# Fewer, larger loads on the sync queue and a copy moved from VectorE to GpSimd, in the last layer of a four-layer kernel

## The chip, the cores and the metric

The kernel runs on one core of one Trainium2 chip. It is written directly on the five engines: TensorE (PE in the profile), VectorE (DVE), ScalarE (ACT), GpSimd (POOL) and SyncE (SP). In the layer looked at here SyncE only issues DMAs, and every DMA of that layer is issued by it. The metric is the time of one execution in microseconds (us), the median of the runs shown. All times below are of the kernel before the change.

## The reference

The input x is 16 batches of 256 channels by 512 positions, with one mask row of 512 per batch. Four layers each add their result to x:

```python
x = x + _L0_cond_ref(x, cond_2048, L0_cond_Wq, L0_cond_Wo)      # attention, 8 heads
x = x + _L1_cond_ref(x, cond_2048[:, None, :])                  # causal depthwise convolution
x = x + _L2_cond_ref(cond_2048, x, L2_cond_W_ih, ...)           # GRU, 256 steps
x = x + _L3_cond_ref(x, cond_2048, L3_cond_Wq, L3_cond_Wk, L3_cond_Wv, L3_cond_b)
```

The change touches the last one alone, an attention with 16 heads of 16 channels:

```python
Q, K, V = (proj(Wq), proj(Wk), proj(Wv))
att = jnp.einsum('bhqd,bhkd->bhqk', Q, K) * (1.0 / math.sqrt(Dh)) + b[0]
att = att * m + (1.0 - m) * NEG_INF
att = jax.nn.softmax(att, axis=-1)
y = jnp.einsum('bhqk,bhkd->bhqd', att, V)
```

## The kernel before, in words

`l3_part` is a software pipeline over the 16 batches. `pipeline` calls each engine's `step(s, par)` for s from -2 to 16, the middle ones in a loop of two steps at a time. In step s the stages work on different batches: for batch s+2 the input is copied, transposed, projected to q and k, split into fp16 parts and stored in DRAM; for batch s+1 the row maxima of all scores are taken and v is made; for batch s the scores, the exponentials and the weighted sums are made; for batch s-1 the sums are divided, the layer's input is added and the result is stored. `active(s, off)` leaves out stages whose batch does not exist.

The order on each engine is written out by hand, as slots. A step has 32 slots on PE, ACT and DVE. On PE each slot holds two score matmuls (L1445), two matmuls of the maxima (L1470), and at the slots of the table `AT` one task: the transposes of the input ("xn", L1483, at slots 2 and 4), the projections (L1487, L1493), the transposes of the maxima (L1499). Odd slots also hold the weighted sums (L1458). PE waits for `xs_in` before the first "xn" task.

Four things lie around the change.

`xs`: at slot 0 of a step DVE copies one batch, 128 partitions by 1024 floats, out of `xT`, which stays in on-chip memory (L1347), and PE transposes it at slots 2 and 4.

The division and the residual: 16 heads are worked in four groups of four (`GH` = 4). Head j of a group has its 16 channels on partitions 32j to 32j+15. For each group GpSimd multiplies the sums by `rden_bc` (the reciprocal denominators, L1231) and then adds them to `out_sb` (the layer's input, L1234); this pair is `finish`. Both operands come from DRAM. `load_rden` (L1093) loads one row of 512 floats per head, repeated on 16 partitions, as four DMAs per group. `load_x3` (L1103) loads 16 rows per head, also as four DMAs per group. `store_out` (L1112) stores four times 16 rows per group. The two buffers of `rden_bc` and of `out_sb` are shared by groups 0 and 2, and 1 and 3.

The maxima: GpSimd splits the 8 rows of negative maxima of a half batch into three fp16 parts with four operations in a row (`split_max`, L1219 to L1225), SP stores them (L1065), waits for the store, and loads them into the score operand `stack` (L1071).

The stack: q and k parts are stored in DRAM by `store_parts` (L1085, three DMAs each, once GpSimd has made the rest part, L1239) and come back as the matmul operand by `load_stack` (L1054 and L1057, six DMAs per half).

All of it is one queue on SP, in program order, so that a wait on one DMA holds up every later one. In a steady step this order is: mask row, denominators of group 3, their read-back, maxima of the second half, reciprocals to DRAM, `load_rden` of groups 0 and 1, `load_x3` of groups 0 and 1, the layer's input to DRAM (L1148), denominators of group 0, `store_out` 0, `load_rden` 2, `store_out` 1, `load_rden` 3, q parts, denominators 1, maxima of the first half, k parts, first half of the stack, `load_x3` of groups 2 and 3, denominators 2, `store_out` 2 and 3, second half of the stack. GpSimd's order in a steady step is: `split_max` of the second half, `finish` 0 and 1, rest part of q, `split_max` of the first half, rest part of k, `finish` 2 and 3.

Before the pipeline starts, GpSimd sets constants: two memsets of the whole stack (L1202), then small ones, then all of `out_sb` (L1210) and all of `rden_bc` (L1212), because only half of their partitions are ever loaded. SP waits for these two before its first step.

Of the kernel before, what the change touches and what calls it, by code (L numbers as in the profile page):

```python
# [28 lines left out]
P = 128  # L29
# [8 lines left out]
QW = 32  # L38
# [911 lines left out]
def l3_part(nc, g):  # L950
# [24 lines left out]
    with ExitStack() as ctx:  # L975
# [67 lines left out]
        def _(sp):  # L1043
# [16 lines left out]
            def store_max_rows(half, made, read):  # L1060

                wait(sp, mp_done, made)

                wait(sp, mrow_loaded[half], read)
                sp.dma_start(g.mrow_dram[half].rearrange("p h n -> h p n"), max_parts[:, :, :]).then_inc(mrow_stored, 16)  # L1065

            def load_max_rows(par, half, stored):

                wait(sp, mrow_stored, stored)
                for hf in range(2):  # L1070
                    sp.dma_start(stack[HALF * hf + KMAX:HALF * hf + KALL, par, 1, HH // 2 * half:HH // 2 * half + HH // 2, :],  # L1071
                                 g.mrow_dram[half].rearrange("p (h f) n -> f p h n", f=2)[hf])\
                      .then_inc(mrow_loaded[half], 16)
# [14 lines left out]
            def load_rden(grp, count):  # L1088

                wait(sp, scaled, count)  # L1090
                for j in range(GH):
                    h = GH * grp + j
                    sp.dma_start(rden_bc[QW * j:QW * j + D3, grp % 2, :], g.rden_dram[h:h + 1, :].broadcast_to([D3, T]))\  # L1093
                      .then_inc(rden_loaded[grp % 2], 16)

            def load_x3(s, grp, stored, count):

                wait(sp, x3_stored, stored)

                wait(sp, out_stored[grp % 2], count)  # L1100
                for j in range(GH):
                    h = GH * grp + j
                    sp.dma_start(out_sb[QW * j:QW * j + D3, grp % 2, :],  # L1103
                                 g.x3_dram[bass.ds(s, 1), h * D3:h * D3 + D3, :].rearrange("o r n -> (o r) n"))\
                      .then_inc(x3_loaded[grp % 2], 16)
# [14 lines left out]
            def step(s, par):  # L1120
# [10 lines left out]
                if active(s, 0):  # L1131
                    store_max_rows(1, n(2, 2), n(32, 0))
                    load_max_rows(par, 1, n(32, 32))
                if active(s, -1):
                    wait(sp, recip_done, n(1, 0))

                    for r in rden_loaded:
                        wait(sp, r, n(128, -128))
# [25 lines left out]
                if active(s, 1):  # L1164
                    store_max_rows(0, n(2, 3), n(32, 32))
                if active(s, 2):
                    store_parts(0, k_stored, n(2, 6))
                if active(s, 1):
                    load_max_rows(1 - par, 0, n(32, 48))
                if active(s, 2):  # L1170
# [22 lines left out]
            sp.wait_ge(v_const, 2)  # L1193
            sp.wait_ge(zeros_set, 2)
# [5 lines left out]
        def _(pool):  # L1200
# [8 lines left out]

            pool.memset(out_sb[:, :, :], 0.0).then_inc(v_const, 1)  # L1210
            pool.wait_ge(v_const, 2)
            pool.memset(rden_bc[:, :, :], 1.0).then_inc(zeros_set, 1)  # L1212
            pool.wait_ge(zeros_set, 2)
# [13 lines left out]
            def finish(s, par, grp):  # L1227

                wait(pool, rden_loaded[grp % 2], 16 * GH * (2 * s + grp // 2 + 1))
# [3 lines left out]
                wait(pool, x3_loaded[grp % 2], 16 * GH * (2 * s + grp // 2 + 1))  # L1233
# [7 lines left out]
            def step(s, par):  # L1241
                if active(s, 0):
                    split_max(2 * s + 1, "mtb", s + 1)
# [12 lines left out]

            pipeline(pool, step, LAST + 1)
# [73 lines left out]
        def _(dve):  # L1331
# [10 lines left out]
            def step(s, par):  # L1342
                for slot in range(SLOTS):
                    if slot == 0 and active(s, 2):

                        wait(dve, ready["xn"], 2 * (s + 2))
                        dve.tensor_copy(xs[:, :, :], g.xT[:, :, bass.ds(s + 2, 1), :].rearrange("p k o t -> p k (o t)")).then_inc(xs_in, 1)  # L1347
# [231 lines left out]
```

## Time and profile before

| what | value |
|---|---|
| median of 3 runs | 2962.73 us (2962.36 to 2963.24) |
| the profiled execution's own time | 2962.36 us |
| its span in the profile | 2960.5 us |
| PE busy | 2666.3 us (90%) |
| DVE busy | 1987.3 us (67%) |
| ACT busy | 1242.2 us (42%) |
| POOL busy | 626.2 us (21%) |
| queue q1 (all of SP's DMAs) | 116444 packets, 124.11 MB, 16.4% of 16 engines |

The span is what the profiler records of the program; the execution's own time is 1.9 us longer and is what the runs measure. Busy times of the engines overlap, and they say nothing of one stage. The last layer starts at about 1982 us, so two thirds of the table belong to the layers before it. In the timeline, "SPq" is a DMA's issue on SyncE, not the transfer, and the bracket behind an instruction gives the time for which its engine stood idle before it and what ended that.

### The profile page before, as it was taken

To read this page: it belongs to the slowest core of one execution; us is meant where nothing else is said; L and a number is where in the kernel's file an instruction comes from. 1 tells how busy PE (TensorE), PEld (TensorE's weight loads), DVE (VectorE), ACT (ScalarE), POOL (GpSimd) and SP (SyncE) were. 2 spreads that over 40 slices of the span, in tenths; PEclk is the share of its full clock that TensorE was granted. 3 is DMA by queue.
4 is the path that set the end of the run, shared out by engine and by line. 5 is a ranking of instruction groups with operands and counts; after the bars stand their busy time and mean duration, and the time that the engine had idled before them with its cause. 6 is when DMAs were issued, how large, how long until landed. Compare 5 with 4: busy or idle time off the path is not lost. (4 is left out here: it accounts for less than half of the span.)

```text
span 2960.5 us, 116462 instructions
## 1 busy us (share of the span) xinstructions
PE 2666.3 (90%) x48668; PEld 1508.7 (51%) x48668; DVE 1987.3 (67%) x3770; ACT 1242.2 (42%) x1939; POOL 626.2 (21%) x721
## 2 busy tenths in 40 slices
PE   6999999999769999999999999974899999999984
PEld 2233333333368888888888888961222222222220
DVE  4555555555668777777777777455877777777770
ACT  1444444444311111111111111111687777777875
POOL 0000000000011121212222221133234443443342
PEclk7999999999989999999999999986999999999997
DMA  1311101101100000000000000003434434444432
GB/s 42 111 32 46 51 26 51 47 29 41 30 14 0 0 0 1 0 0 0 1 0 1 0 0 0 0 2 77 94 87 120 108 99 117 99 109 107 101 89 48
DMA packets 120018, 131.74 MB, mean 44 GB/s; under 512 B 30478, under 2 KB 83632, under 8 KB 119900
## 3 DMA queue, kind: packets, MB, share of 16 engines
q1 hardware_dynamic: 116444, 124.11, 16.4%
q10 hardware_dynamic: 3456, 6.29, 0.7%
q8 instruction: 45, 0.74, 0.1%
q14 instruction: 73, 0.60, 0.1%
HBM read 85.92 MB, written 44.40 MB: 44 GB/s over the span
## 5 line engine op out<-in xcount | busy, mean ns | idle before, releaser
L839 PE MATMUL exp_ps<-region,gru_hT 128*16 128x128 f32 x16384 | 498.4, 274 | 54.7 <-DVE gru_hT L922 44.3
L1367 DVE TENSOR_REDUCE x<-exp_ps 128x2 f32<-128x1024 f32 x352 | 427.0, 1222 | 121.2 <-PE exp_ps L1470 120.7
L839 PEld LDWEIGHTS exp_ps<-region,gru_hT 128*16 128x16 f32 x16384 | 428.4, 103 | 122.3 <-DVE gru_hT L922 122.3
L1309 ACT ACTIVATE region<-exp_ps,x 128x1024 f32<-128x1024 f32 x336 | 370.0, 1108 | 88.5 <-PE exp_ps L1445 88.5
L539 DVE TENSOR_REDUCE l_maxes<-exp_ps 128x2 f32<-128x1024 f32 x176 | 215.3, 1225 | 223.3 <-PE exp_ps L605 221.1
L864 ACT ACTIVATE gru_r<-exp_ps 128x128 f32<-128x128 f32 x256 | 71.0, 277 | 624.4 <-PE exp_ps L839 624.4
L770 POOL TENSOR_TENSOR xT<-xT,gru_hT 128x64 f32 (+1 forms) x256 | 133.4, 521 | 913.1 <-DVE gru_hT L922 895.8
L891 DVE SCALAR_TENSOR_TENSOR xT<-x,condT,xT (+1 forms) x420 | 318.3, 801 | 0.0
L824 PE MATMUL exp_ps<-region,gru_x_st 128*32 128x128 f32 x8192 | 286.0, 274 | 0.0
L1458 PE MATMUL bank<-region,x 128*17 128x512 f32 x2048 | 269.5, 598 | 8.7 <-ACT region L1309 5.3
L839 PE MATMUL bank<-region,gru_hT 128*16 128x128 f32 (+1 forms) x8192 | 270.5, 273 | 0.0
L447 ACT ACTIVATE l_probs<-exp_ps 128x1024 f32<-128x1024 f32 x160 | 163.8, 1023 | 206.8 <-PE exp_ps L611 206.8
L839 PEld LDWEIGHTS bank<-region,gru_hT 128*16 128x16 f32 (+1 forms) x8192 | 227.2, 104 | 0.0
L824 PEld LDWEIGHTS exp_ps<-region,gru_x_st 128*32 128x32 f32 x8192 | 226.0, 110 | 0.1
L1367 DVE TENSOR_REDUCE x<-bank 128x2 f32<-128x1024 f32 x160 | 194.8, 1217 | 32.1 <-PE bank L1470 31.1
L1309 ACT ACTIVATE region<-bank,x 128x1024 f32<-128x1024 f32 x176 | 195.4, 1110 | 41.2 <-PE bank L1445 40.4
L868 ACT ACTIVATE gru_n<-bank 128x128 f32<-128x128 f32 x256 | 71.0, 277 | 334.1 <-DVE bank L911 334.1
L605 PE MATMUL exp_ps<-l_kq 32*128 32x512 f32 x704 | 205.8, 672 | 5.6 <-DVE l_maxes L539 4.8
L1470 PE MATMUL exp_ps<-region 52*128 52x512 f16 x704 | 137.0, 387 | 57.1 <-DVE x L1367 23.1
L907 DVE TENSOR_TENSOR gru_m<-exp_ps,gru_r 128x128 f32<-128x128 f32 x256 | 74.3, 290 | 154.6 <-PE exp_ps L839 145.9
L611 PE MATMUL exp_ps<-l_kq 32*128 32x512 f32 x640 | 174.0, 620 | 0.0
L1487 PE MATMUL bank<-x 128*128 128x512 f32 x256 | 149.6, 671 | 13.7 <-ACT l_neg_max L1266 10.3
(167 smaller groups left out, 3879.1 us busy)
## 6 DMA issues: line engine op xcount, KB each, us to landing
region<-key_query_scratch SPq DMA_DIRECT2D x128, 192.0 KB
key_query_scratch<-x SPq DMA_DIRECT2D x48, 256.0 KB, 2.4
key_query_scratch<-region SPq DMA_DIRECT2D x48, 256.0 KB, 2.5
l_xin<-in_x SPq DMA_DIRECT2D x16, 512.0 KB, 4.3
l_rden<-rden_scratch SPq DMA_DIRECT2D x128, 64.0 KB, 2.0
l_xres<-in_x SPq DMA_DIRECT2D x16, 512.0 KB, 3.7
x_scratch<-x SPq DMA_DIRECT2D x16, 512.0 KB, 2.8
l_rden<-rden_scratch SPq DMA_DIRECT2D x256, 32.0 KB, 1.8
```

The source lines that it names most:

```text
L447: act.activation(probs[:, 2 * (seg % 2) + hp, :, :], tasks.bank_of("st", slot)[:, :, :], ACT.Exp, scale=scale)\
L539: dve.tensor_reduce(maxes[:, half, qt, 2 * hp:2 * hp + 2], tasks.bank_of("max", slot)[:, :, :], AX_X, ALU.max)\
L605: last = pe.matmul(tasks.bank(at["max"])[:, i, :], kq[rows, 1 - par, half, qt * P:qt * P + P], kq[rows, 1 - par, half, :], start=True, sto ...
L611: last = pe.matmul(tasks.bank(at["st"])[:, i, :], kq[rows, par, grp, kt * P:kt * P + P], kq[rows, par, grp, :], start=False, stop=True)
L824: last = pe.matmul(out[QW * j:QW * j + QW, 0:P], x_st[:, par, k, :, :], group_of(wi[:, k, gate, :], j), start=False, stop=True, skip_group ...
L839: last = pe.matmul(out[QW * j:QW * j + rows, cols], hT[:, p, k, state], group_of(wh[:, k, gate, :], j), start=False, stop=True, skip_group ...
L891: dve.scalar_tensor_tensor(out=acc, in0=src, scalar=g.condT[:, tt, tap:tap + 1], in1=more, op0=ALU.mult, op1=ALU.add).then_inc(conv_done, 1)
L1309: act.activation(probs[:, 2 * (seg % 2) + hp, :, :], pairs[ring.place[2 * slot]][:, :, :], ACT.Exp, scale=factors[:, 2:3])\
L1367: dve.tensor_reduce(maxes[:, half, qt, head % HH:head % HH + 2], pairs[ring.place[2 * slot + 1]][:, :, :], AX_X, ALU.max).then_inc(taken[" ...
L1458: last = pe.matmul(o_ps[QW * j:QW * j + VW, :], v_sb[:, par, kt, GH * grp + j, :], probs[:, 2 * (seg % 2) + j // 2, j % 2, :], start=(kt = ...
L1470: last = pe.matmul(pairs[ring.place[2 * slot + 1]][:, hf, :], stack[rows, 1 - par, 1, h, qt * P:qt * P + P], stack[rows, 1 - par, 0, h, :] ...
L1487: last = pe.matmul(out, w_sb[:, "qk".index(kind), part, idx * P:idx * P + P], xn[:, par, part, :], start=(part == 0), stop=(part == CC - 1))
```

## The change

It has five parts. The one copy of `xs` goes from DVE's slot 0 to the head of GpSimd's step. `load_rden` becomes one DMA per group, to all 128 partitions, each head's row repeated 32 times. `load_x3` becomes two DMAs per group: one of overlapping windows, three times 32 rows to partitions 0 to 95, and one of 16 rows for the fourth head. `store_max_rows` and `load_max_rows` become one function, so that for the first half of the maxima the wait and the load now stand ahead of the k parts. The memset of `rden_bc` goes, that of `out_sb` shrinks to the last 32 partitions, and SP no longer waits for either.

```diff
-            def store_max_rows(half, made, read):
+            def store_max_rows(par, half, made, read, stored):
                 wait(sp, mp_done, made)
                 wait(sp, mrow_loaded[half], read)
                 sp.dma_start(g.mrow_dram[half].rearrange("p h n -> h p n"), max_parts[:, :, :]).then_inc(mrow_stored, 16)
-            def load_max_rows(par, half, stored):
                 wait(sp, mrow_stored, stored)
                 for hf in range(2):
...
             def load_rden(grp, count):
                 wait(sp, scaled, count)
-                for j in range(GH):
-                    h = GH * grp + j
-                    sp.dma_start(rden_bc[QW * j:QW * j + D3, grp % 2, :], g.rden_dram[h:h + 1, :].broadcast_to([D3, T]))\
-                      .then_inc(rden_loaded[grp % 2], 16)
+                sp.dma_start(rden_bc[:, grp % 2, :], g.rden_dram[GH * grp:GH * grp + GH, :]
+                             .rearrange("j (o n) -> j o n", o=1).broadcast_to([GH, QW, T])).then_inc(rden_loaded[grp % 2], 16)
 
             def load_x3(s, grp, stored, count):
                 wait(sp, x3_stored, stored)
                 wait(sp, out_stored[grp % 2], count)
-                for j in range(GH):
-                    h = GH * grp + j
-                    sp.dma_start(out_sb[QW * j:QW * j + D3, grp % 2, :],
-                                 g.x3_dram[bass.ds(s, 1), h * D3:h * D3 + D3, :].rearrange("o r n -> (o r) n"))\
-                      .then_inc(x3_loaded[grp % 2], 16)
+                rows = g.x3_dram[bass.ds(s, 1), GH * D3 * grp:GH * D3 * (grp + 1), :].rearrange("o r n -> (o r) n")
+                windows = bass.AP(tensor=rows.tensor, offset=rows.offset, ap=[[D3 * T, GH - 1], [T, QW], [1, T]])
+                sp.dma_start(out_sb[0:QW * (GH - 1), grp % 2, :], windows).then_inc(x3_loaded[grp % 2], 16)
+                sp.dma_start(out_sb[QW * (GH - 1):QW * (GH - 1) + D3, grp % 2, :], rows[D3 * (GH - 1):D3 * GH, :])\
+                  .then_inc(x3_loaded[grp % 2], 16)
...
                 if active(s, 1):
-                    store_max_rows(0, n(2, 3), n(32, 32))
+                    store_max_rows(1 - par, 0, n(2, 3), n(32, 32), n(32, 48))
                 if active(s, 2):
                     store_parts(0, k_stored, n(2, 6))
-                if active(s, 1):
-                    load_max_rows(1 - par, 0, n(32, 48))
-                if active(s, 2):
...
-            sp.wait_ge(v_const, 2)
-            sp.wait_ge(zeros_set, 2)
             pipeline(sp, step, LAST + 1)
...
-            pool.memset(out_sb[:, :, :], 0.0).then_inc(v_const, 1)
-            pool.wait_ge(v_const, 2)
-            pool.memset(rden_bc[:, :, :], 1.0).then_inc(zeros_set, 1)
-            pool.wait_ge(zeros_set, 2)
+            pool.memset(out_sb[QW * (GH - 1):P, :, :], 0.0).then_inc(v_const, 1)
...
             def step(s, par):
+                if active(s, 2):
+                    wait(pool, ready["xn"], 2 * (s + 2))
+                    b = s + 2
+                    if not isinstance(s, int):
+                        b = pool.snap(pool.to_reg(s + 2))
+                    pool.tensor_copy(xs[:, :, :], g.xT[:, :, bass.ds(b, 1), :].rearrange("p k o t -> p k (o t)")).then_inc(xs_in, 1)
                 if active(s, 0):
                     split_max(2 * s + 1, "mtb", s + 1)
...
+            pool.wait_ge(v_const, 2)
             pipeline(pool, step, LAST + 1)
...
                 for slot in range(SLOTS):
-                    if slot == 0 and active(s, 2):
-                        wait(dve, ready["xn"], 2 * (s + 2))
-                        dve.tensor_copy(xs[:, :, :], g.xT[:, :, bass.ds(s + 2, 1), :].rearrange("p k o t -> p k (o t)")).then_inc(xs_in, 1)
```

The counts on which GpSimd waits in `finish` follow the number of DMAs (16 per group instead of 64 for the denominators, 32 instead of 64 for the input).

What SP issues after the reciprocals have gone to DRAM (L1139 before, L1134 after) in step 1, before the change:

```order
L1139 DMA rden_scratch<-x 128x64
L1093 DMA l_rden<-rden_scratch 16x512 x8
L1103 DMA l_out<-x_scratch 16x512 x8
L1148 DMA x_scratch<-x 128x2x512
L1078 DMA den_scratch<-x 4x512
L1112 DMA out<-l_out 16x512 x4
L1093 DMA l_rden<-rden_scratch 16x512 x4
```

And after it (`load_rden` is L1088 there, `load_x3` L1099 and L1100, the store of the input L1143, `store_out` L1108):

```order
L1134 DMA rden_scratch<-x 128x64
L1088 DMA l_rden<-rden_scratch 128x1x512 x2
L1099 DMA l_out<-x_scratch 96x1x512
L1100 DMA l_out<-x_scratch 16x512
L1099 DMA l_out<-x_scratch 96x1x512
L1100 DMA l_out<-x_scratch 16x512
L1143 DMA x_scratch<-x 128x2x512
L1075 DMA den_scratch<-x 4x512
L1108 DMA out<-l_out 16x512 x4
L1088 DMA l_rden<-rden_scratch 128x1x512
```

Sixteen issues have become six between the reciprocals and the input's store; the rows of 2 KB that they write have become more (two times 128 and two times 112, in place of two times 64 and two times 64).

Around the first half of the maxima SP had, in the same step:

```order
L1065 DMA max_scratch<-x 8x3x512
L1085 DMA key_query_scratch<-region 128x2x512 x3
L1071 DMA region<-max_scratch 3x4x512 x2
L1054 DMA region<-key_query_scratch 48x4x512 x2
L1057 DMA region<-mask_bias_rows 4x4x512
```

and has now:

```order
L1065 DMA max_scratch<-x 8x3x512
L1068 DMA region<-max_scratch 3x4x512 x2
L1082 DMA key_query_scratch<-region 128x2x512 x3
L1054 DMA region<-key_query_scratch 48x4x512 x2
L1057 DMA region<-mask_bias_rows 4x4x512
```

The load of the maxima, which waits for its store, has moved ahead of the k parts.

On GpSimd, from the end of step 1 into the loop, after the change (`finish` is L1217 and L1220, `split_max` begins with L1205, the copy is L1234):

```order
L1217 TENSOR_TENSOR x<-x,l_rden 128x512
L1220 TENSOR_TENSOR l_out<-l_out,x 128x512
L74 UNCONDITIONAL_BRANCH
L74 ISA
L1233 ISA
L1234 ISA x2
L1234 COPY x<-xT 128x1024
L49 REGISTER_ALU
L49 ISA
L1205 TENSOR_TENSOR x<-l_neg_max,x 8x512
```

The copy stands behind `finish` of the last group of the step before and ahead of `split_max`. Before the change nothing stood between those two.

## Rows read from the trace of the kernel before

**Rows 1.** Windows view of one steady step, columns by engine, clock, DMA share, GB/s

```profile
2463.80:2517.71 53.91, 49.32 (x306) 14.00 (x304) 41.51 (x37) 42.76 (x46) 22.26 (x19) 1.00 0.46 107
```

**Rows 2.** Timeline around that step's start: start us, us, engine, line [idle before, releaser]

```profile
2463.80 1.19 DVE L1347 COPY x<-xT 128x1024 f32 x1
2464.52 1.42 POOL L1234 TENSOR_TENSOR l_out<-l_out,x 128x512 f32<-128x512 f32 x1
...
2467.04 0.10 PEld L1445 LDWEIGHTS exp_ps<-region 55*128 55x128 f16 x2 [0.85 <-DVE x L1367]
...
2468.45 0.65 PE L1483 MATMUL bank<-ident,x 128*128 128x128 f32 x4 [0.80 <-ACT l_neg_max L1266]
```

**Rows 3.** Timeline of SP's DMA issues in that step

```profile
2467.76 0.85 SPq L1054 DMA_DIRECT2D region<-key_query_scratch  x2
...
2476.08 0.29 SPq L1065 DMA_DIRECT2D max_scratch<-x  x1
2477.70 1.52 SPq L1071 DMA_DIRECT2D region<-max_scratch  x2
2479.33 0.34 SPq L1139 DMA_DIRECT2D rden_scratch<-x  x1
2481.62 3.58 SPq L1093 DMA_DIRECT2D l_rden<-rden_scratch  x8
...
2504.33 1.41 SPq L1085 DMA_DIRECT2D key_query_scratch<-region  x3
...
2508.07 0.83 SPq L1054 DMA_DIRECT2D region<-key_query_scratch  x2
```

**Rows 4.** Timeline of GpSimd in that step

```profile
2490.99 1.09 POOL L1234 TENSOR_TENSOR l_out<-l_out,x 128x512 f32<-128x512 f32 x1
...
2495.53 1.25 POOL L1219 TENSOR_TENSOR x<-l_neg_max,x 8x512 f16<-8x512 f32 x1 [1.36 <-ACT l_neg_max L1266]
...
2499.32 1.15 POOL L1225 TENSOR_TENSOR x<-l_neg_max,x 8x512 f16<-8x512 f32 x1
2502.17 2.13 POOL L1239 TENSOR_TENSOR region<-region 128x1024 f16<-128x1024 f32 x1 [1.70 <-ACT region L1276]
```

**Rows 5.** DMA view, 2902.9 to 2903.4 us: the first maxima load (L1071) alone

```profile
DMA packets 15, 0.01 MB, mean 25 GB/s; under 512 B 3, under 2 KB 15, under 8 KB 15
```

**Rows 6.** DMA view, 2935.8 to 2936.3 us: the first load of L1093 alone

```profile
DMA packets 32, 0.03 MB, mean 66 GB/s; under 512 B 16, under 2 KB 16, under 8 KB 32
...
q1 hardware_dynamic: 32, 0.03, 19.9%
```

**Rows 7.** DMA view, 2019.2 to 2020.6 us: the store of the layer's input (L1148)

```profile
q1 hardware_dynamic: 247, 0.48, 87.5%
```

**Rows 8.** DMA view, 2938.5 to 2942.9 us: eight loads of L1103

```profile
DMA packets 300, 0.30 MB, mean 68 GB/s; under 512 B 154, under 2 KB 154, under 8 KB 300
...
q1 hardware_dynamic: 300, 0.30, 29.3%
```

**Rows 9.** Landing times of L1093, source view

```profile
DMA to landing us min/median/max: 1.7/1.8/3.4
```

**Rows 10.** DMA view, 2508 to 2516 us in 40 slices: share of 16 engines in tenths

```profile
DMA  0100056799999999999999999999999771544600
```

**Rows 11.** Timeline of SP and GpSimd in the last two steps

```profile
2904.74 3.90 SPq L1093 DMA_DIRECT2D l_rden<-rden_scratch  x8
...
2929.39 0.50 SPq L1078 DMA_DIRECT2D den_scratch<-x  x1
...
2934.99 1.24 SPq L1093 DMA_DIRECT2D l_rden<-rden_scratch  x3
...
2956.02 1.09 POOL L1234 TENSOR_TENSOR l_out<-l_out,x 128x512 f32<-128x512 f32 x1
```

**Rows 12.** Source views of L1212 and L1347: count, ns min/median/max, first and last start

```profile
L1212 POOL MEMSET l_rden<- x1: 1110/1110/1110, 2012.8 to 2012.8; 128x1024 f32 x1
...
L1347 DVE COPY x<-xT x16: 682/1260/1577, 2013.7 to 2787.4; 128x1024 f32 x12, 128x1024 f32<-128x1024 f32 x4
```

More of the change, by code:

```diff
@@ L1131, in step @@
                 if active(s, 0):
-                    store_max_rows(1, n(2, 2), n(32, 0))
-                    load_max_rows(par, 1, n(32, 32))
+                    store_max_rows(par, 1, n(2, 2), n(32, 0), n(32, 32))
                 if active(s, -1):
@@ L1137, in step @@
                     for r in rden_loaded:
-                        wait(sp, r, n(128, -128))
+                        wait(sp, r, n(32, -32))
                     sp.dma_start(g.rden_dram.rearrange("h (a n) -> (h a) n", n=DEN), den_c[:, :]).then_inc(rden_stored, 16)
@@ L1227, in finish @@
             def finish(s, par, grp):
-                wait(pool, rden_loaded[grp % 2], 16 * GH * (2 * s + grp // 2 + 1))
+                wait(pool, rden_loaded[grp % 2], 16 * (2 * s + grp // 2 + 1))
                 wait(pool, o_taken, 4 * s + grp + 1)
@@ L1232, in finish @@
                 wait(pool, weighted, 4 * s + grp + 1)
-                wait(pool, x3_loaded[grp % 2], 16 * GH * (2 * s + grp // 2 + 1))
+                wait(pool, x3_loaded[grp % 2], 32 * (2 * s + grp // 2 + 1))
                 pool.tensor_tensor(out_sb[:, grp % 2, :], out_sb[:, grp % 2, :], o_sb[:, par, grp, :], ALU.add).then_inc(scaled, 1)
```

## The prediction

> **What bounds the kernel now.** I read the windows view first, then the timeline around a step's start, then SyncE's and GpSimd's own timelines, and last the DMA view of short stretches in which one transfer runs alone. A steady step takes 53.91 us, of which PE is busy 49.32, at the full granted clock [rows 1]. DVE is busy 41.51, GpSimd 22.26. So PE sets the pace, and the change takes nothing off PE. It can gain only where PE waits for something it makes earlier, and lose where it makes PE wait. At the step's start PE's first transpose of the new batch (L1483) begins at 2468.45, released by ACT [rows 2]; `xs` has been ready since 2464.99.
>
> Behind PE runs a second, serial chain: SP's queue, the transfers and GpSimd. It goes once round per step and has little slack. Its only waits for the rest of the machine on the way from `load_rden` to the stack load are 1.36 us ahead of `split_max` and 1.70 us ahead of the rest part of k [rows 4]. Whether the change lengthens this chain decides the case.
>
> **DVE's copy goes away.** It takes 1.19 us here, 0.68 to 1.58 over all 16 [rows 2, 12]. The reduce behind it starts half a microsecond later than its matmul allows, and the bank it frees is taken by L1445 at 2467.04, where the 0.85 us is the weight load's ordinary place behind a busy PE [rows 2]. I cost it at nothing. If I am wrong the most it can give is 12 steps by 1.19, 14 us; nothing in the rows excludes a small part of that, and I take none. GpSimd's add beside the copy takes 1.42 instead of 1.09 [rows 2, 4], so GpSimd gets 0.3 us back.
>
> **GpSimd's copy comes.** GpSimd ends its last `finish` at 2465.94 and the copy is needed at 2468.45 [rows 2], a margin of 2.5 us. The trace has no such copy. The nearest row below is a memset of the same shape, 1.11 [rows 12]; above, a two-input operation of the same size, 2.13 [rows 4]. I take 1.1, the size's one-stream row; both ends fit in the margin. This cover lasts only while `finish` does not get later. The Trainium skill, "GPSIMD Engine Reference", section "Performance versus the Vector engine", puts a tight one-input loop at 1.8 cycles an element at best; that is about 1.5 us as an estimate for 1024 elements, and would add 0.4 us once.
>
> **Before the pipeline.** The memset of `rden_bc` starts at 2012.8 and takes 1.11; the first DVE copy starts at 2013.7 [rows 12]. GpSimd can now begin its copy at 2012.8 instead: a gain of 0.5 us with a copy of 1.1, a loss of 0.6 with 2.13. I take -0.5.
>
> **The loads.** How a transfer is spread is to be seen in the small packets that close it. The first maxima load has 3 partitions outermost at its destination: it came as 12 packets of 1 KB and 3 small ones [rows 5]. A load of 16 rows came as 16 of 2 KB and 16 small ones [rows 6]. I read a small packet as the end of one engine's share: three engines worked in the first, sixteen in the second. In the new `load_rden` the source has 4 heads outermost, and in the new windows load 3 windows. If the source side limits as the destination side did, the first runs on 4 engines with 32 packets of 2 KB each, the second on 3 engines with 32 each, where before every engine had one packet per DMA. (The Trainium skill, "DMA: Bandwidth & Descriptors", section "Why a DMA increments its semaphore by 16 and not by 1", says that the outermost sizes of both sides decide, by the largest number up to 16 that divides both, and that from SP the lowest-numbered engines are taken. Rows 5 agree for one side; no row shows which engines are taken.)
>
> Price of a 2 KB packet: 19.9% of 16 engines over 0.5 us is 1.59 us for 16 packets and their small ones, 0.099 each [rows 6]; I take 0.09 without the small one. From below, 87.5% of 16 over 1.4 us for 0.48 MB (234 packets) is 0.084 [rows 7]; from above, 29.3% of 16 over 4.4 us for the 146 packets over 512 B is 0.14 [rows 8]. A load of one packet per engine lands after 1.8 us [rows 9].
>
> **The chain of the new kernel, with no wait for PE in it,** from one `load_rden` to that of the next step, if all these loads share the same first three engines:
> - two loads of reciprocals and two groups of the input queue 32+32+33+33 packets on the first engine: 1.8 + 129 x 0.09 = 13.4 us; the add of group 1 1.09: 14.5. Before: 2481.62 to 2492.08, 10.5 [rows 3, 4].
> - rest part of q 2.13, `split_max` from 2495.53 to 2500.47, 4.94 [rows 4]: 21.6.
> - maxima to DRAM, 1.62 until the load; the load 1.63; k parts until the stack load 3.74 [rows 3]: 28.6. Here the moved wait counts. In step with PE it would be free: the maxima are out at 2500.5, landed 1.6 later, loaded at 2503.8, and the k parts wait for GpSimd until 2504.30 anyway [rows 4].
> - the stack's packets fill all engines until 6.0 us after its issue (the nines end at slice 31 of 40) [rows 10]; then groups 2 and 3 of the input, 64 x 0.09 = 5.8, and 0.3 to land: 40.7; the add of group 3 1.09: 41.8. Its issues are 8 fewer, but the engines, not SP, are late here.
> - from the end of `finish` to the second half of the stack 1.82 (2465.94 to 2467.76), from there to the next `load_rden` 13.86 [rows 2, 3]: 57.4 us.
>
> That is 3.5 us more than 53.91, and PE is tied to it by the copy, which now stands behind `finish` 3. So the chain, not PE, sets the step. First late copy (step 2): `load_rden` at 17.8 after the step's start, 41.8 to the end of `finish`, copy and hand-over 1.2: 60.8, needed at 53.9 + 4.65 = 58.6, a stall of 2.2. The copies of steps 3 to 13 follow at 3.5 each: 38.5. Together 40.7.
>
> **The end.** Nothing covers the last two rounds. Round 15 runs from 2904.74 to the denominators' store at 2929.39, 24.6 us [rows 11]. New: group 0's input lands at 1.8 + 96 x 0.09 = 10.4; its add, four stores, the add of group 1 and four stores bring SP to 16.3; the third and fourth `load_rden` follow these, the fourth ends at 20.9; groups 2 and 3 of the input end at 26.7, the add at 27.8, the last stores are issued by 29.6. +5.0. Round 16 from 2934.99 to the end of `finish` at 2957.11 is 22.1 [rows 11], new 27.8: +5.7. Together +10.7.
>
> **Sum**, against the profiled execution's own 2962.36: + 40.7 + 10.7 - 0.5 = 3013.3, and 0.4 more for the median of the runs (2962.73), 3013.7; I say 3013. With 0.084 a packet the step grows by 2.3 instead of 3.5 (193 packets of the chain): about +34, 2997. With 0.105, halfway between a quiet packet and the burst, about +90, 3053.
>
> **Rivals.**
> - *The new loads use all sixteen engines* (15%). For it: fewer issues of 0.45 us each (3.58 for eight) [rows 3] is 20 issues less per step. Against it: rows 5. Then the round never bounds, steps stay at 53.91, and the ends shrink: round 16 to 15.6 (loads landed after 2.4 and 4.0, six POOL operations and eight stores), -6.5; round 15 by 1.5 only, as ACT's sums release it; -0.5 ahead: 2954.
> - *Few engines, but other ones for each load, so that they do not queue behind each other, or several packets under way at once* (10%). A load then takes 4.6 us, group 1 is done after 9.0 instead of 10.5, the chain keeps its slack, the ends gain 2.9 and 1.5: 2958. Counted with it, a spread load and a GpSimd copy of over 2.5 us, 3%, which would give the gain back.
> - *As forecast, but each packet at the burst's 0.14* (6%). The chain is 9.7 us longer still: 11.9 + 11 x 13.2 + some 33 at the ends, about 3150.
> - *The queue lengthens but a later wait is met first, the first half of the stack at slot 0 of the next step* (5%): the same chain length, the stall shown on L1470 instead of L1483; 3000 to 3020.
>
> **Chances.** The forecast itself holds 61%, with 2997 to 3053 as its own range. A measurement here can tell about 0.2%, 5.9 us, from no change. Faster by more: 15% and a point for a gain on DVE that I cost at nothing, 0.16. Within 0.2%: 0.13. Slower: 61 + 6 + 5, with rounding 0.71. The range of 8 in 10 leaves out the sixteen-engine case below and the burst above: 2957 to 3055.
>
> **What would show each step.** `load_rden` alone with 4 small closing packets, the windows load with 3; landings near 4.6 us or more where `load_rden` had 1.8; the group 1 add ending over 13 us after the first `load_rden`; steps of 57 us in the middle of the layer; PE's L1483 waiting for GpSimd's copy; the last round ending 31 us after its first `load_rden` where it took 25.5; queue q1 moving some 15 MB more (per step 16 heads by 16 rows and 4 groups by 48 rows of 2 KB more, 0.9 MB). The forecast is wrong if sixteen small packets close these loads, or if steps stay at 53.9.

## The result, and the profile after

The changed kernel takes 3044.63 us (median of 4 runs, 3042.71 to 3047.30) where the kernel before took 2962.98 on the same chip: a ratio of 1.0273, 95% interval 1.0256 to 1.0289, about 82 us slower. Forecast were 3013 and slower; the direction holds and the time is inside the range (2957 to 3055), but the cost came out 82 where I had summed 51. The profiled execution has a span of 3041.0 us, 80.5 more than before.

The page of the changed kernel first: the row of busy times, SP's queue, and the chain that ended last (shares of the span, by engine). The last line is the same chain on the page of the kernel before.

```profile
PE 2689.0 (88%) x48668; PEld 1509.0 (50%) x48668; DVE 1971.6 (65%) x3754; ACT 1245.7 (41%) x1939; POOL 635.5 (21%) x736
...
q1 hardware_dynamic: 116892, 138.77, 16.5%
...
DMA 14%; SPq 8%; POOL 5%; PE 3%; issue 2%; DVE 1%; ACT 1%; POOLq 0%; ACTq 0%
...
PE 21%; DVE 4%; ACT 3%; issue 2%; SPq 1%; DMA 1%; POOL 1%; ACTq 0%; DVEq 0%; POOLq 0%
```

The queue moves 14.7 MB more than before, as summed, and its share of sixteen engines is unchanged: nothing on the page looks full. But the chain that ended last now runs through transfers, SP and GpSimd, and PE has 3% of the span in it where it had 21%. The windows view of one step in mid-layer, to be laid beside [rows 1]:

```profile
2557.69:2616.91 59.22, 50.60 (x305) 14.29 (x305) 40.50 (x35) 43.01 (x46) 23.07 (x20) 0.96 0.42 113
```

59.22 us in place of 53.91, with nearly the same busy time on every engine. Where the step's chain goes is in SP's timeline (compare [rows 3]):

```profile
2571.75 1.19 SPq L1088 DMA_DIRECT2D l_rden<-rden_scratch  x2
...
2593.56 0.29 SPq L1065 DMA_DIRECT2D max_scratch<-x  x1
2597.16 1.55 SPq L1068 DMA_DIRECT2D region<-max_scratch  x2
...
2602.54 0.82 SPq L1054 DMA_DIRECT2D region<-key_query_scratch  x2
...
2617.77 0.85 SPq L1054 DMA_DIRECT2D region<-key_query_scratch  x2
...
2630.84 1.20 SPq L1088 DMA_DIRECT2D l_rden<-rden_scratch  x2
```

and in GpSimd's and PE's (compare [rows 2, 4]):

```profile
2577.05 1.09 POOL L1217 TENSOR_TENSOR x<-x,l_rden 128x512 f32<-128x512 f32 x1 [14.53 <-DMA l_rden<-rden_scratch]
2582.26 1.09 POOL L1220 TENSOR_TENSOR l_out<-l_out,x 128x512 f32<-128x512 f32 x1 [4.11 <-DMA l_out<-x_scratch]
...
2585.46 1.09 POOL L1220 TENSOR_TENSOR l_out<-l_out,x 128x512 f32<-128x512 f32 x1 [1.07 <-DMA l_out<-x_scratch]
...
2614.78 1.09 POOL L1220 TENSOR_TENSOR l_out<-l_out,x 128x512 f32<-128x512 f32 x1 [0.49 <-DMA l_out<-x_scratch]
2615.82 1.04 POOL L1234 COPY x<-xT 128x1024 f32 x1
...
2616.91 1.12 PE L1473 MATMUL bank<-ident,x 128*128 128x128 f32 x4 [4.31 <-POOL x L1234]
```

PE's first transpose stands 4.31 us behind GpSimd's copy, and the copy stands behind a `finish` whose loads come late. After such a stop PE gets less clock. The step of the windows view above begins behind one of 4.16 us, and this is the same view of the 4.7 us around its start (granted clock third from the end):

```profile
2557.00:2561.70 4.70, 4.01 (x20) 1.11 (x20) 1.23 (x1) 1.60 (x2) 4.46 (x5) 0.64 0.58 121
```

0.64 is a mean between the two levels, 1.2 and 2.4 GHz, and PE is busy 1.3 us longer in the step than before the change. That is not what lengthens the step: from this round's load of reciprocals to the next, every wait of GpSimd (14.53, 4.11, 1.07, 15.48 and 0.49 us) ends with a transfer and none with PE or ACT.

The DMA view shows why the loads come late, in two quiet stretches of the last round: 3010.8 to 3012.8 us, where the reciprocals' loads run alone, and 3016 to 3018 us, where the windows load does.

```profile
DMA packets 96, 0.20 MB, mean 98 GB/s; under 512 B 0, under 2 KB 0, under 8 KB 96
...
q1 hardware_dynamic: 96, 0.20, 25.5%
...
DMA packets 66, 0.13 MB, mean 67 GB/s; under 512 B 1, under 2 KB 1, under 8 KB 66
...
q1 hardware_dynamic: 66, 0.13, 18.6%
```

25.5% of sixteen engines is 4.1 engines, 18.6% is 3.0; a packet takes 2 us x 4.08 / 96 = 0.085 and 2 us x 2.98 / 66 = 0.090 us. That is as many engines as heads stand outermost in the one load's source, four, and windows in the other's, three.

The 80.5 us by place, with a round counted from one store of the reciprocals to the next: the first one comes 2.3 earlier than before; the first 13 rounds take 772.6 instead of 701.8 (59.4 against 54.0 each), +70.9; the next one 47.2 against 47.0, +0.3; the last one 35.8 against 30.4, +5.4; from there to the end 33.3 against 27.0, +6.3.

### The profile page after: what moved, and what is told of

The parts are those of the page before. It is cut to its first block and busy times, and to the rows that moved or that the text cites. A ratio compares the mean times of both kernels' runs of the same rounds, so it can differ in the third digit from the quotient of the medians.

```text
span 3041.0 us, 116061 instructions
## 1 busy us (share of the span) xinstructions
PE 2689.0 (88%) x48668; PEld 1509.0 (50%) x48668; DVE 1971.6 (65%) x3754; ACT 1245.7 (41%) x1939; POOL 635.5 (21%) x736
## 5 line engine op out<-in xcount | busy, mean ns | idle before, releaser
L1448 PE MATMUL bank<-region,x 128*17 128x512 f32 x2048 | 282.0, 624 | 8.7 <-ACT region L1303 5.3
L1477 PE MATMUL bank<-x 128*128 128x512 f32 x256 | 148.3, 665 | 13.7 <-ACT l_neg_max L1260 10.3
```

The source lines that it names most:

```text
L1448: last = pe.matmul(o_ps[QW * j:QW * j + VW, :], v_sb[:, par, kt, GH * grp + j, :], probs[:, 2 * (seg % 2) + j // 2, j % 2, :], start=(kt = ...
L1477: last = pe.matmul(out, w_sb[:, "qk".index(kind), part, idx * P:idx * P + P], xn[:, par, part, :], start=(part == 0), stop=(part == CC - 1))
```

## The experiments

Twelve kernels ran. Each time below is a ratio to the kernel before on the same chip, whose median was 2958 to 2960 us there; 0.1% is 3 us.

**1. The same rows and bytes, on sixteen engines.** From the changed kernel:

```diff
-                sp.dma_start(rden_bc[:, grp % 2, :], g.rden_dram[GH * grp:GH * grp + GH, :]
-                             .rearrange("j (o n) -> j o n", o=1).broadcast_to([GH, QW, T])).then_inc(rden_loaded[grp % 2], 16)
+                for j in range(GH):
+                    h = GH * grp + j
+                    sp.dma_start(rden_bc[QW * j:QW * j + QW, grp % 2, :], g.rden_dram[h:h + 1, :].broadcast_to([QW, T]))\
+                      .then_inc(rden_loaded[grp % 2], 16)
...
-                windows = bass.AP(tensor=rows.tensor, offset=rows.offset, ap=[[D3 * T, GH - 1], [T, QW], [1, T]])
-                sp.dma_start(out_sb[0:QW * (GH - 1), grp % 2, :], windows).then_inc(x3_loaded[grp % 2], 16)
+                windows = [bass.AP(tensor=rows.tensor, offset=rows.offset + D3 * T * j, ap=[[T, QW], [1, T]]) for j in range(GH - 1)]
+                for j in range(GH - 1):
+                    sp.dma_start(out_sb[QW * j:QW * j + QW, grp % 2, :], windows[j]).then_inc(x3_loaded[grp % 2], 16)
```

> The changed kernel, but every load of reciprocals as four DMAs of 32 rows and every windows load as three DMAs of 32 rows: the same rows and bytes, spread over sixteen engines. Theory A (the few engines are what costs): a load has 2 packets per engine, SP's issues are again as in the kernel before, the ring from one load of reciprocals to the next fits in 53.9 us, and the time is 2955 to 2968 us. Theory B (the bytes: 14.7 MB more cost, however spread): it stays near 3040 us. Theory C (the copy behind the last finish, or the maxima's load ahead of the k parts, is what costs): near 3040 us as well, as both stay in.

Measured: 0.9999, interval 0.9990 to 1.0009, 2959.28 us. Its queue's row and, from SP's timeline, the maxima's store and their load:

```profile
q1 hardware_dynamic: 123612, 138.79, 17.7%
```

```profile
2601.00 0.30 SPq L1065 DMA_DIRECT2D max_scratch<-x  x1
2602.64 1.54 SPq L1068 DMA_DIRECT2D region<-max_scratch  x2
```

The same 138.8 MB as after, the same copy on GpSimd, the same order of the maxima, and the whole loss is gone. Theories B and C fall: without the few engines nothing is lost. (How much of the loss they cause alone, and how much only together with the new place of the maxima's load, is the matter of experiments 2 and 3.) The maxima's store lands in 1.64 us here and in 3.60 in the changed kernel. What stands ahead of it there is to be seen in the DMA view of 2594.6 to 2596.4 us, between the two:

```profile
DMA packets 185, 0.17 MB, mean 97 GB/s; under 512 B 18, under 2 KB 182, under 8 KB 185
...
q1 hardware_dynamic: 185, 0.17, 28.4%
```

28.4% of sixteen is 4.5 engines. Nearly all of these packets are under 2 KB, so they are no longer the reciprocals' rows: they are the q parts, stored behind the third and fourth loads of reciprocals, of which these few engines still have their share to move, and then the maxima.

**2. The maxima's load back behind the k parts**, from the changed kernel.

```diff
                 if active(s, 1):
-                    store_max_rows(1 - par, 0, n(2, 3), n(32, 32), n(32, 48))
+                    store_max_rows(0, n(2, 3), n(32, 32))
                 if active(s, 2):
                     store_parts(0, k_stored, n(2, 6))
+                if active(s, 1):
+                    load_max_rows(1 - par, 0, n(32, 48))
```

> The changed kernel, but the load of the first half's maxima again behind the k parts. Theory A: SP no longer stands 3.6 us behind the maxima's store; the k parts go out when GpSimd has the rest part (24.1 us after the first load of reciprocals), the stack load at about 27.9 in place of 30.8. Each step is up to 2.9 us shorter: 3010 us, between 3005 and 3025. Theory B (the place of that load is hidden): 3044 us.

Measured: 1.0152 (1.0133 to 1.0171), 3003.41 us. SP's timeline:

```profile
2567.60 0.29 SPq L1065 DMA_DIRECT2D max_scratch<-x  x1
2569.69 1.41 SPq L1085 DMA_DIRECT2D key_query_scratch<-region  x3
2571.14 1.56 SPq L1071 DMA_DIRECT2D region<-max_scratch  x2
2573.44 0.83 SPq L1054 DMA_DIRECT2D region<-key_query_scratch  x2
```

From the maxima's store to the stack's load it takes 5.84 us where the changed kernel takes 8.98, and steps are 56.6 us on average. Theory A: 2.8 us a step, 36 us in all.

**3. The same order on the kernel before**, where it is the only edit.

```diff
-                    store_max_rows(0, n(2, 3), n(32, 32))
+                    store_max_rows(1 - par, 0, n(2, 3), n(32, 32), n(32, 48))
                 if active(s, 2):
                     store_parts(0, k_stored, n(2, 6))
-                if active(s, 1):
-                    load_max_rows(1 - par, 0, n(32, 48))
```

> The kernel before with the maxima's load of the first half ahead of the k parts, nothing else. Theory A: while PE sets the pace, SP's wait of 1.6 us for the store lies beside the 3.7 us that pass until GpSimd has the k parts; no change, 2958 to 2966 us. Theory B (the wait costs on its own what undoing it gave in the changed kernel, 38 us): 3000 us.

Measured: 1.0015 (1.0006 to 1.0024), 2962.55 us. Some 4 us, against 36 in the changed kernel. One edit has two prices: where PE sets the step it lies beside GpSimd's wait, where the chain sets it, it is on the path. The 4 us were not expected, and I did not trace them.

**4. The copy on VectorE again**, and out of GpSimd's step, from the changed kernel.

```diff
                 for slot in range(SLOTS):
+                    if slot == 0 and active(s, 2):
+                        wait(dve, ready["xn"], 2 * (s + 2))
+                        dve.tensor_copy(xs[:, :, :], g.xT[:, :, bass.ds(s + 2, 1), :].rearrange("p k o t -> p k (o t)")).then_inc(xs_in, 1)
```

> The changed kernel, but the copy of xs again on VectorE at slot 0. Theory A: the loads are as long as they were, but PE no longer waits at its first transposes for GpSimd's last finish; what is left is the first half of the stack (17.8 + 30.8 + 6.0 = 54.6 us after a step's start) and GpSimd's own ring (4.9 + 5.5 + 43.9 = 54.3): steps of about 54.5 to 55.5, and 11 us at the end, 2980 to 2995 us. Theory B (the copy's place only shows a wait that would be met anyway): 3035 to 3045 us.

Measured: 1.0292 (1.0274 to 1.0311), no faster than the changed kernel; my theory A missed by 50 us. PE's and VectorE's timelines show what took the copy's place:

```profile
2623.68 0.55 DVE L1345 RECIPROCAL x<-x 128x64 f32<-128x64 f32 x1 [5.05 <-DMA x<-den_scratch]
...
2625.37 0.39 PE L1432 MATMUL bank<-region 55*128 55x512 f16 x2 [3.90 <-DVE x L1354]
```

Group 3's denominators are stored at the head of the next step, so on SP's queue they stand behind the last `finish` and the second half of the stack. VectorE takes its reciprocal in a fixed place of its order and stops there for 5.05 us; PE then waits 3.90 for a reduce behind it. SP's next load of reciprocals comes 59.42 us after the last one, as with the copy. So PE has two ties to the ring, and cutting one leaves the ring as it is. (No run cuts both.)

**5. Each load of reciprocals as two DMAs of two heads**, from the changed kernel.

```diff
-                sp.dma_start(rden_bc[:, grp % 2, :], g.rden_dram[GH * grp:GH * grp + GH, :]
-                             .rearrange("j (o n) -> j o n", o=1).broadcast_to([GH, QW, T])).then_inc(rden_loaded[grp % 2], 16)
+                for a in range(0, GH, 2):
+                    sp.dma_start(rden_bc[QW * a:QW * a + 2 * QW, grp % 2, :], g.rden_dram[GH * grp + a:GH * grp + a + 2, :]
+                                 .rearrange("j (o n) -> j o n", o=1).broadcast_to([2, QW, T])).then_inc(rden_loaded[grp % 2], 16)
```

> The changed kernel, but each load of reciprocals as two DMAs of two heads, the same 128 rows. Theory A (a DMA takes as many engines as divide both outermost sizes, and always the same first ones): both DMAs go to the same two engines with 64 packets each, 5.2 us a group in place of 2.6. The ring grows by some 8 to 10 us a step and the ends by some 15: about 3160 us, between 3130 and 3190. Theory B (each DMA takes other engines in turn): four engines with 32 packets as before, 3040 to 3050 us.

Measured: 1.0880 (1.0862 to 1.0898), 3220.24 us, slower than either theory had it. SP's timeline, the maxima and the turn of the loop:

```profile
2607.40 0.54 SPq L1065 DMA_DIRECT2D max_scratch<-x  x1
2614.36 1.54 SPq L1068 DMA_DIRECT2D region<-max_scratch  x2
...
2637.76 0.29 SPq L1057 DMA_DIRECT2D region<-mask_bias_rows  x1
2645.53 0.38 SPq L1122 DMA_DIRECT2D x<-in_cond  x1
```

The store of the maxima now lands after 6.96 us: 1.64, 3.60 and 6.96 with sixteen, four and two engines under the load ahead of it. (The Trainium skill, "DMA: Bandwidth & Descriptors", section "Why a DMA increments its semaphore by 16 and not by 1": the largest number up to 16 that divides both outermost sizes, from SP always the lowest-numbered engines. By that, both DMAs go to the same two; this run agrees, as the view below has 2.1 engines busy. That they are the lowest-numbered no run here shows.) The DMA view of 2609.5 to 2612.5 us, while the store waits:

```profile
DMA packets 100, 0.15 MB, mean 50 GB/s; under 512 B 4, under 2 KB 50, under 8 KB 100
...
q1 hardware_dynamic: 100, 0.15, 13.2%
```

Steps grow by 9.5 us, from 59.3 to 68.8, as Theory A had it, and the last rounds and the end by 29 in all, where it had some 15. The rest, 27 us, is something else: every second step, where SP's loop turns, takes 74.2 instead of 68.8. At the turn shown SP issues nothing for 7.5 us (2638.05 to 2645.53), 2.0 in the changed kernel.

**6. The new load of reciprocals alone**, on the kernel before.

```diff
-                for j in range(GH):
-                    h = GH * grp + j
-                    sp.dma_start(rden_bc[QW * j:QW * j + D3, grp % 2, :], g.rden_dram[h:h + 1, :].broadcast_to([D3, T]))\
-                      .then_inc(rden_loaded[grp % 2], 16)
+                sp.dma_start(rden_bc[:, grp % 2, :], g.rden_dram[GH * grp:GH * grp + GH, :]
+                             .rearrange("j (o n) -> j o n", o=1).broadcast_to([GH, QW, T])).then_inc(rden_loaded[grp % 2], 16)
```

> The kernel before with the new load of reciprocals alone (four engines, 32 packets each). Theory A (a ring through SP, the transfers and GpSimd that had about 3.1 us of slack and now takes 59.3 us): the input's 16-row loads issue while the reciprocals drain, group 1 is done after about 10.7 us where it was 10.5, and the maxima's store, late or not, holds nothing up, since its load stands behind the k parts. The ring stays within its slack: 2960 to 2968 us. Theory B (each load costs its own share of the 82 us, by its packets): near 3000 us.

Measured: 1.0136 (1.0120 to 1.0153), 2997.07 us, 40 us that Theory A had at nothing. The steps alternate, 56.3 and 59.5 us, and the long ones hold the turn of SP's loop again. SP's timeline, then VectorE's, then the windows view (us, PE's busy time first, granted clock third from the end), and the DMA view of 2537 to 2543 us:

```profile
2534.92 0.29 SPq L1057 DMA_DIRECT2D region<-mask_bias_rows  x1
2543.19 0.39 SPq L1123 DMA_DIRECT2D x<-in_cond  x1
...
2547.80 0.55 DVE L1356 RECIPROCAL x<-x 128x64 f32<-128x64 f32 x1 [6.33 <-DMA x<-den_scratch]
```

```profile
2544.00:2547.50 3.50, 0.30 (x4) 0.00 (x0) 0.00 (x0) 1.07 (x2) 0.00 (x0) 1.00 0.37 90
2547.50:2551.00 3.50, 1.51 (x5) 0.69 (x6) 3.19 (x4) 0.86 (x1) 0.00 (x0) 0.73 0.10 20
2551.00:2555.00 4.00, 4.00 (x14) 0.29 (x12) 2.02 (x2) 1.36 (x2) 0.00 (x0) 0.50 0.13 44
```

```profile
q1 hardware_dynamic: 193, 0.17, 22.6%
q14 instruction: 3, 0.02, 1.8%
```

SP stands still for 8.0 us (2535.21 to 2543.19). Its earlier transfers have drained by about 2539, and after that nothing moves but two of the three packets of the instruction queue (q14). VectorE stops for 6.33 us at the reciprocal, PE is idle for most of 3.5 us and then gets half its clock (1.2 of 2.4 GHz) for 4 us more, so that the following step is late too. In the two steps ahead of the loop (55.4 and 54.2; 55.9 and 53.8 before) nothing is lost, so there the ring fits, as Theory A said. Inside the loop the run does not tell the ring's cost from that of the stops. The time is the one that Theory B named, but 27 of its 40 us lie in the five long steps alone (59.5 us or nearly, against 54.0), which a cost by packets does not explain. This run moves 97 instruction packets, experiment 5 too; the kernel before has 73, the changed one 71, and neither has these gaps. I read the stop as SP fetching its loop anew, which no run shows. What brings it about stays open too: both programs issue fewer DMAs in that loop than the kernel before, but the changed kernel issues fewer still and does not stop.

**7. The new loads of the input alone**, on the kernel before.

```diff
+                windows = bass.AP(tensor=rows.tensor, offset=rows.offset, ap=[[D3 * T, GH - 1], [T, QW], [1, T]])
+                sp.dma_start(out_sb[0:QW * (GH - 1), grp % 2, :], windows).then_inc(x3_loaded[grp % 2], 16)
+                sp.dma_start(out_sb[QW * (GH - 1):QW * (GH - 1) + D3, grp % 2, :], rows[D3 * (GH - 1):D3 * GH, :])\
+                  .then_inc(x3_loaded[grp % 2], 16)
```

(in place of the four loads of 16 rows)

> The kernel before with the new loads of the layer's input alone (three engines, 32 packets each, and one of 16 rows). Theory A: the windows are issued after eight loads of reciprocals (3.6 us), group 1 is done after about 12.0 us (before 10.5), and after the stack's load the last groups come 1.5 us later too: 3.0 us more against 3.1 us of slack, so steps of 53.9 to 54.5 and some 2 us in each of the last two rounds: 2964 to 2975 us. Theory B (own share of the 82 us): near 3000 us.

Measured: 1.0125 (1.0109 to 1.0140), 2995.92 us, 37 in place of 5 to 15. There are no gaps here (72 instruction packets): steps are 55.7 us on average, which makes 23 us, and the two last rounds and the end are some 13 longer together, where Theory A had 4 and the whole change has 12. The time is again the one that Theory B named; experiment 8 tests its reason. GpSimd's and VectorE's timelines:

```profile
2513.92 2.13 POOL L1240 TENSOR_TENSOR region<-region 128x1024 f16<-128x1024 f32 x1 [0.75 <-ACT region L1277]
...
2544.34 0.55 DVE L1359 RECIPROCAL x<-x 128x64 f32<-128x64 f32 x1 [1.53 <-DMA x<-den_scratch]
```

GpSimd still waits 0.75 us for ACT before the k parts, so the first part of the chain has slack left. Yet VectorE now waits 1.5 to 3.6 us a step for the denominators. The slack of [rows 4], 1.36 + 1.70, lies ahead of the k parts only. Behind them, over the stack, the last `finish`, the denominators and the reciprocal, there was none: in the kernel before, VectorE already waits 0.2 to 0.9 us at that place in ten steps.

**8. Group 3's denominators stored ahead of the stack's second half**, on the kernel of experiment 7, on the changed kernel, and on the kernel before.

```diff
-                    store_den(1 - par, 3, n(4, 0))
                     wait(sp, den_stored, n(64, 0))
...
+                if active(s, 0):
+                    store_den(par, 3, n(4, 4))
                 if active(s, 2):
                     wait(sp, st_ready, n(32, 32))
```

> The kernel with the new loads of the input alone, and the store of group 3's denominators moved from the head of the next step to ahead of the second half of the stack. Theory A (the ring has two arcs; the 3.1 us of slack lie on the first, from the reciprocals' load to the k parts, and none on the second, from the stack's first half over the last finish and group 3's denominators to VectorE's reciprocal, which stalls 2 to 3 us a step there): the move takes 2.5 us out of the second arc, the stalls go, steps return to 53.9, and what stays are the ends: 2996 falls to 2966, between 2960 and 2975 us. Theory B (the new loads cost by themselves, wherever the denominators are stored): 2993 to 2999 us.

> The changed kernel with the same move of group 3's denominators. Theory A: the whole ring of 59.3 us sets the step and gets 2.5 us shorter, 13 times: 3044 falls by 33 to 3011, between 3003 and 3020 us. Theory B (PE's tie to GpSimd's copy behind the last finish sets the step, which the denominators do not touch): 3040 to 3047 us.

> The kernel before with the same move. Theory A: VectorE waits 0.2 to 0.9 us at each reciprocal, 5 us in all, and 6 us in the last step but one; that goes where PE follows it: 3 to 8 us faster, 2950 to 2956 us against 2958 to 2960. Theory B (PE hides those waits): no change within 0.1%.

Measured: on the kernel of experiment 7 1.0060 (1.0044 to 1.0075), so 19 us of its 37 back; on the changed kernel 1.0246 (1.0230 to 1.0261), 8 us back; on the kernel before 1.0001 (0.9992 to 1.0010). The first gives back 19 of the 30 us of Theory A, which is too much for Theory B: steps fall from 55.7 to 54.5 us, but VectorE still waits 1.4 to 2.3 us in each, so the second part of the chain is shorter and not yet short enough. The second gives back 8 of 33, which lies between the two theories' ranges, and its interval meets that of the changed kernel (1.0256 to 1.0289); PE still waits 3.87 us for GpSimd's copy. SP's timeline of the changed kernel with the move:

```profile
2616.27 0.87 SPq L1054 DMA_DIRECT2D region<-key_query_scratch  x2
...
2621.85 0.30 SPq L1065 DMA_DIRECT2D max_scratch<-x  x1
2624.17 1.54 SPq L1068 DMA_DIRECT2D region<-max_scratch  x2
2625.82 0.34 SPq L1133 DMA_DIRECT2D rden_scratch<-x  x1
2627.45 1.20 SPq L1088 DMA_DIRECT2D l_rden<-rden_scratch  x2
```

From the end of the last `finish` (2613.78) to the next load of reciprocals it takes 13.7 us where it took 15.0: 1.3 less, not 2.5. The moved store of 0.6 us now stands ahead of the stack's second half, and the maxima's store lands after 2.32 us instead of 1.64. Steps go from 59.4 to 58.6 on average. In the kernel before VectorE's short waits vanish and the time does not move, so PE had covered them: Theory B there.

**9. The copy alone on GpSimd**, on the kernel before.

```diff
             def step(s, par):
+                if active(s, 2):
+                    wait(pool, ready["xn"], 2 * (s + 2))
...
+                    pool.tensor_copy(xs[:, :, :], g.xT[:, :, bass.ds(b, 1), :].rearrange("p k o t -> p k (o t)")).then_inc(xs_in, 1)
                 if active(s, 0):
                     split_max(2 * s + 1, "mtb", s + 1)
```

> The kernel before with the copy of xs on GpSimd behind the last finish, nothing else. Theory A: GpSimd is done 2.5 us before PE needs the copy and the copy takes 1.04 us, so it is free, and VectorE's freed 1.2 us a step are worth nothing, since PE does not wait for them: 2958 to 2966 us. Theory B (VectorE's copy stood ahead of a reduce that PE waits for): up to 14 us faster, 2949 us. Theory C (PE is tied to GpSimd and slips with it): slower by more than 6 us.

Measured: 1.0005 (0.9996 to 1.0014), 2959.55 us. Free on both sides, as costed.

**10. The input's loads in SP's gaps**, on the kernel before, an attempt at a kernel faster than both.

```diff
                     store_den(1 - par, 3, n(4, 0))
+                    load_x3(s - 1, 0, n(16, 0), n(128, -128))
...
+                    load_x3(s - 1, 1, n(16, 0), n(128, -128))
                     wait(sp, rden_stored, n(16, 0))
                     load_rden(0, n(4, -4))
                     load_rden(1, n(4, -4))
-                    load_x3(s - 1, 0, n(16, 0), n(128, -128))
-                    load_x3(s - 1, 1, n(16, 0), n(128, -128))
```

> The kernel before, its loads as they were (16 rows each), but the input of group 0 loaded between the store and the read-back of group 3's denominators, and that of group 1 between the reciprocals' store and their load, where SP stands idle for a landing (2.5 and 1.6 us in a steady step). Theory A: in the steady step PE sets the pace and nothing changes; in the last two rounds 3.6 us of issues leave the path each and 0.4 to 1.1 us come back where the gaps are shorter: 5.7 us faster, 2950 to 2955 us against 2958 to 2960. Theory B (the second arc has no slack, so whatever delays the denominators' read-back costs in every step): 0.5 us or more a step, no gain or a loss, 2958 to 2968 us.

Measured: 0.9992 (0.9983 to 1.0001), 2957.02 us, a third of what I expected and not told from no change. The kernel before stays the one to keep.

## Why the prediction was right or wrong, point by point

**What bounds the kernel.** That PE sets the step before, and that a chain through SP, transfers and GpSimd could take over, held: 59.2 us a step with PE at 3% of the chain. The two waits of [rows 4] were taken as the chain's whole slack. Experiment 7 shows that they are good for the first part of the chain alone. The sum did not suffer, as it walked the chain once round.

**VectorE's copy at nothing, GpSimd's at 1.1.** Right: 1.04 us in the row above and no change in experiment 9. The Trainium skill's rate in "GPSIMD Engine Reference", section "Performance versus the Vector engine", gave an estimate of 1.5 us; the trace does not bear that out.

**Before the pipeline.** Forecast -0.5. PE's first transpose of the layer starts at 2013.07 instead of 2014.61, 1.5 us earlier; 1.0 of it was there before the layer began, in layers where nothing was changed, so 0.5 to 0.6 is the prologue. The first store of the reciprocals comes 2.3 earlier; the rest of that I did not pin down.

**Few engines, and which.** Right: four and three busy engines in the DMA view, 0.085 and 0.090 us a packet against 0.09, and experiment 1 takes the loss away with the bytes left in. The rival with sixteen engines is out by that view; the one with other engines for each load is out by experiment 5, where two DMAs of two heads keep 2.1 engines busy.

**The chain, mark by mark** from a load of reciprocals (2571.75), forecast and measured: group 1's add done 14.5, 14.8; `split_max` done 21.6, 21.8; maxima's load issued 23.2, 25.4; first half of the stack issued 28.6, 30.8; last `finish` done 41.8, 44.1; next load of reciprocals 57.4, 59.1. One mark takes nearly all of the miss: the maxima's store. I took its 1.62 us from [rows 3], a row in which nothing stood ahead of it. In the new kernel the fourth load of reciprocals has just put 32 packets on four engines, which the store must cross: 3.60. With them the q parts are late on these engines too. I had counted those packets for the input's loads, not for the small transfer behind them. In this round the last leg, from `finish` to the next load, gives 0.6 back (15.0 for 15.7), so the round is 1.7 longer than summed; over the 13 rounds the average is 5.45 us of growth for 3.5, 2.0 more a round and 26 in all. The other 5 come from how many rounds I let pay: 2.2 once and 3.5 eleven times, where thirteen rounds paid. 40.7 + 26 + 5 is 72; 71 were measured.

**The range.** 2997 to 3053 holds the measured 3045, but for another reason than the one it was drawn for. Its width came from the price of a packet, 0.084 to 0.105, and that price was right at 0.09; the missed 31 us came from the store and the number of rounds. The upper price was called halfway between a quiet packet and the burst, which would be 0.115 and not 0.105. That the miss fell inside is in part luck.

**The tie.** "PE is tied to it by the copy" is true of the row, but the copy is not the cause of the tie. Without the copy behind `finish` (experiment 4) PE stops at a reduce behind VectorE's reciprocal instead, and the time is the same.

**The moved wait.** I had it free in step with PE and at 1.62 us a step in the chain. Right in kind, too small in size: instead of nothing some 4 us in experiment 3, and instead of 1.62 a step 2.8, 36 us in all, in experiment 2.

**The end.** +5.4 and +6.3 for +5.0 and +5.7. Right.

**The burst's packet price.** Out: 0.085 and 0.090 were measured where one load runs alone, and the marks of the chain above come within 0.3 us of 0.09 a packet up to the maxima's store.

## What to carry to other kernels

Fewer DMAs can cost more when few rows, heads or windows stand outermost on one of their sides (here four and three): look at how many engines are busy while one load runs alone, and then ask which small store that someone waits for stands behind it on these engines. Slack read from a wait belongs to the part of the ring on which that wait lies; to know what a longer part costs, walk the rest of the ring as well. And before undoing one tie of the pacing engine to a late chain, look for the second one.

## What was not expected of the hardware

More bytes cost nothing in this kernel: 14.7 MB more over sixteen engines changed the time by no more than 0.1% (experiment 1). One larger DMA on SP takes longer to issue than a small one, 0.56 us for 128 rows (two in 1.19) and 0.78 for 96, against 0.45 for 16 [rows 3]. In two of the programs SP stood still for 7.2 to 8.1 us at each turn of its loop, while two or three packets of the instruction queue moved, which lengthened every second step by 5 us (by 3, with 2 more in the step behind it, in experiment 6); the instruction queue's packet count on the page (97 against 71 to 74) told these two programs from the others. And once PE had stood idle for most of 3.5 us it ran at a granted clock of 0.50, its lower level of 1.2 GHz, for 4 us, so a stop of PE costs more than its own length where PE sets the step.
